# A pre-norm layer on eight cores: four weight sums made ahead in three stages, earlier transform bursts, and evictions between sums

### What is the reference?

```python
# x: (2, 4096, 2048) f32; each core owns 1024 tokens and reads the 4096 of its batch
h = layernorm(x)
qf, kf = h @ Wq.T, h @ Wk.T                  # rank 64; the scores of all 16 heads are equal
attn = softmax(qf @ kf.T)
x = x + (attn @ (h @ Wv.T)) @ Wo.T           # Wv, Wo: 2048 x 2048
h = layernorm(x)
hidden = silu(h @ W1.T) * (h @ W3.T)         # W1, W3: 8192 x 2048
hidden = fwht(hidden)                        # Hadamard transform of 8192, over sqrt(8192)
out = x + hidden @ W2.T                      # W2: 2048 x 8192
```

### Which lines change?

- All four sums (T4 too) are made ahead. GpSimd makes 16 units during attention, in buffer sets of `T_SETS` (three sets for units 0 to 8, two for 9 to 15), and issues a load after the next unit's sums; VectorE makes 8 units after attention (loads between those of the value weights, in four sets) and 8 during the gate products. `cast_b21`, `w2_scratch` and `w_diff` are gone; B21 of the first use is loaded from the f32 input.
- ScalarE's wait for the stores is split: copy 8 of the first half waits for set 2, copies 0 and 8 of the second half for sets 1 and 0.
- Bursts 0 to 3 run inside the last two gate and up products; of the later ones ScalarE takes 3 of 4 evictions every second time.
- In the down products the evictions of a finished sum stand between the preparations of the next; the last two quads of the last sum run tile by tile.

```diff
-STREAM = [(o, blk, q) for o in range(2)
-          for blks in (("b11",), ("b21",), ("t2",), ("t1",), ("t3",), ("b22",), ("b21", "t2"))
-          for q in range(NQ) for blk in blks]
-SLOT_OF = [s for o in range(2) for s in range(7) for n in range(16 if s == 6 else 8)]
-NT_A = 18
+BLOCKS = ("b11", "b21", "t2", "t1", "t3", "b22", "t4")
+STREAM = [(o, s, q) for o in range(2) for s in range(7) for q in range(NQ)]
+T_SETS = [0, 1, 2] * 3 + [0, 1, 0, 1, 0, 1, 0] + [4, 5, 6, 7] * 2 + [3] * 8
+NT_A = 16
+NT_V = 24
 NT = 32
...
+        tb = [[carve(R2 + off * KB + 2 * k * KB, BF16, 1024) for k in range(4)] for off in (8, 0, 24)]
         tb.append([carve(off, BF16, 1024) for off in (R3 + 8 * KB, R0 + 110 * KB, R0 + 118 * KB)])
+        tb += [[carve(R1 + (8 * i + 2 * k) * KB, BF16, 1024) for k in range(4)] for i in range(4)]
...
-        def burst_base(i):
-            return 4 if i < 16 else 0
+        def burst_banks(i):
+            return (2, 5, 6, 7) if i < 4 else (4, 5, 6, 7) if i < 16 else (0, 1, 2, 3)
+
+        def act_units(i):
+            return 3 if i >= 16 and i % 2 == 0 else 2
+
+        def act_count(i):
+            return sum(act_units(n) for n in range(i + 1))
+
+        def dve_count(i):
+            return 4 * (i + 1) - act_count(i)
...
             def load_t(u):
...
+                i = T_SETS[u]
+                if u < 2:
                     e.wait_ge(s_K, 28)
-                elif 3 <= u < NT_A:
-                    e.wait_ge(s_tst[i], 48 * (u // 3))
+                elif u == 2:
+                    e.wait_ge(s_K, 32)
                 elif u == NT_A:
+                    e.wait_ge(s_lred, 16)
+                elif t_turn(u) >= 1:
+                    e.wait_ge(s_tst[i], 64 * t_turn(u))
+                for k, src in enumerate((0, 1, 3, 2)):
+                    e.dma_start(out=tb[i][k], in_=t_part(w2H, u)[src, :, :]).then_inc(s_tld[i], 16)
+
+            def t_sums(u):
+                b11, b12, b22, b21 = tb[T_SETS[u]]
+                e.wait_ge(s_tld[T_SETS[u]], 64 * t_turn(u) + 64)
+                e.tensor_tensor(b11, b12, b11, ALU.subtract).then_inc(s_tb, 1)
+                e.tensor_tensor(b12, b22, b12, ALU.subtract).then_inc(s_tb, 1)
+                e.wait_ge(s_tb, 4 * u + 1)
+                e.tensor_tensor(b22, b22, b11, ALU.subtract).then_inc(s_tb, 1)
+                e.wait_ge(s_tb, 4 * u + 3)
+                e.tensor_tensor(b21, b21, b22, ALU.subtract).then_inc(s_tb, 1)
+
+            load_t(0)
+            load_t(1)
+            load_t(2)
+            for u in range(NT_A):
+                t_sums(u)
+                if u >= 1:
+                    later = [v for v in range(u + 1, NT_A) if T_SETS[v] == T_SETS[u - 1]]
+                    if later:
+                        load_t(later[0])
...
+                else:
+                    e.wait_ge(s_tst[3], 64 * n)
                 for k, src in enumerate((0, 1, 3)):
-                    e.dma_start(out=tb[i][k], in_=w2H[o, src, q, :, half * 1024:(half + 1) * 1024]
-                                ).then_inc(s_tld[i], 16)
-
...
+            def load_b21(n):
+                e.wait_ge(s_tst[3], 64 * n + 48)
+                e.dma_start(out=tb[3][0], in_=t_part(w2H, NT_V + n)[2, :, :]).then_inc(s_tld[3], 16)
...
@@ -314,16 +336,10 @@
             e.wait_ge(s_ST, 32)
             load_wv(0)
             load_wv(1)
-            for n in range(4):
-                cast_b21(n)
             e.wait_ge(s_ay, 20)
             load_wo(0)
-            cast_b21(4)
-            cast_b21(5)
             load_wo(1)
             e.wait_ge(s_ay, 24)
-            cast_b21(6)
...
@@ -334,6 +350,11 @@
                     e.wait_ge(s_ay, 32)
                 e.wait_ge(s_v, i - 3)
                 load_wv(i)
+                if i == 6:
+                    load_t(NT_A)
+                    load_t(NT_A + 1)
+                if 7 <= i <= 12:
+                    load_t(NT_A + i - 5)
...
+                if m >= 3 and m % 3 == 0 and (m - 3) // 3 < NT - NT_V:
+                    load_t3((m - 3) // 3)
...
@@ -352,29 +375,20 @@
                     e.wait_ge(s_lp, p_count(m - 2, 4))
                 e.dma_start(out=w3_sb[m % 2].rearrange("p a c q -> p (a c q)"),
                             in_=w3H[m, :, :]).then_inc(s_w3[m % 2], 16)
-                if m >= 3 and m % 2 == 1 and NT_A + (m - 3) // 2 < NT:
-                    load_t(NT_A + (m - 3) // 2)
-                if m % 4 == 2:
-                    cast_b21(8 + m // 4)
-            for n, (o, blk, q) in enumerate(STREAM):
+                if m >= 4 and m % 3 == 1 and (m - 4) // 3 < NT - NT_V:
+                    load_b21((m - 4) // 3)
...
-                    e.wait_ge(s_conv, 16 * 16)
                 if n == 16:
-                    for k in range(3):
-                        e.wait_ge(s_tst[k], 48 * (NT_A // 3))
-                    e.wait_ge(s_tst[3], 48 * (NT - NT_A))
+                    for i in range(8):
+                        e.wait_ge(s_tst[i], 64 * T_SETS.count(i))
                 if n >= 8:
-                    of, bf, qf_ = STREAM[n - 8]
-                    s = SLOT_OF[n - 8]
-                    if s == 6 and bf == "t2":
-                        e.wait_ge(s_w2t, 8 * of + qf_ + 1)
-                    else:
-                        e.wait_ge(s_quad, quad_count(of, s, qf_))
-                src = {"b11": w2H[o, 0, q, :, :], "b22": w2H[o, 3, q, :, :], "b21": w2_dram[o, q, :, :],
+                    e.wait_ge(s_quad, n - 7)
+                blk = BLOCKS[s]
+                src = {"b11": w2H[o, 0, q, :, :], "b21": w2H[o, 2, q, :, :], "b22": w2H[o, 3, q, :, :],
                        "t1": ws_dram[o, 0, q, :, :], "t3": ws_dram[o, 1, q, :, :],
-                       "t2": ws_dram[o, 2, q, :, :]}[blk]
+                       "t2": ws_dram[o, 2, q, :, :], "t4": ws_dram[o, 3, q, :, :]}[blk]
                 e.dma_start(out=w2_sb[n % 8].rearrange("p c o -> p (c o)"), in_=src).then_inc(s_w2[n % 8], 16)
...
             for u in range(NT_A):
-                store_t(u)
+                for k in range(4):
+                    store_t(u, k, s_tb, 4 * u + k + 1)
             e.wait_ge(s_ay, 32)
             for ic in range(3):
                 load_xb(ic)
+            for u in range(NT_A, NT_V):
+                for k in range(4):
+                    store_t(u, k, s_tbv, 4 * (u - NT_A) + k + 1)
+            for i in range(4, 8):
+                e.wait_ge(s_tst[i], 128)
...
-                if hf == 1:
-                    for k in range(3):
-                        e.wait_ge(s_tst[k], 48 * (NT_A // 3))
                 for dc in range(16):
+                    i = {(0, 8): 2, (1, 0): 1, (1, 8): 0}.get((hf, dc))
+                    if i is not None:
+                        e.wait_ge(s_tst[i], 64 * T_SETS.count(i))
...
-            for v in range(5, 8):
-                tail_silu(v)
...
-            for i in range(4):
-                h2_evict(i)
+                if act_units(i) == 3:
+                    e.activation(hp[i // 16][:, 2 * k + 1, :], bank[burst_banks(i)[3]], AF.Copy,
+                                 scale=FWHT_SCALE).then_inc(s_h2e, 1)
+
+            tail_silu(5)
+            tail_silu(6)
+            h2_evict(0)
+            h2_evict(1)
+            tail_silu(7)
+            h2_evict(2)
+            h2_evict(3)
...
+            for u in range(NT_A, NT_V):
+                b11, b12, b22, b21 = tb[T_SETS[u]]
+                n = 4 * (u - NT_A)
+                e.wait_ge(s_tld[T_SETS[u]], 64 * t_turn(u) + 64)
+                e.tensor_tensor(b11, b12, b11, ALU.subtract).then_inc(s_tbv, 1)
+                e.tensor_tensor(b12, b22, b12, ALU.subtract).then_inc(s_tbv, 1)
+                e.wait_ge(s_tbv, n + 1)
+                e.tensor_tensor(b22, b22, b11, ALU.subtract).then_inc(s_tbv, 1)
+                e.wait_ge(s_tbv, n + 3)
+                e.tensor_tensor(b21, b21, b22, ALU.subtract).then_inc(s_tbv, 1)
...
-                if m >= 3 and m % 2 == 1 and NT_A + (m - 3) // 2 < NT:
-                    t_sums(m)
+                if m >= 2 and m % 3 == 2 and (m - 2) // 3 < NT - NT_V:
+                    t_sums((m - 2) // 3)
+                if m >= 3 and m % 3 == 0 and (m - 3) // 3 < NT - NT_V:
+                    t4_sum((m - 3) // 3)
...
-            def w_diff(o, s, q):
-                nx, ny = stream_index(o, s, q, "b21"), stream_index(o, s, q, "t2")
-                e.wait_ge(s_w2[nx % 8], 16 * (nx // 8 + 1))
-                e.wait_ge(s_w2[ny % 8], 16 * (ny // 8 + 1))
-                e.tensor_tensor(w2_sb[nx % 8], w2_sb[nx % 8], w2_sb[ny % 8], ALU.subtract).then_inc(s_w2t, 1)
-
             def prepare(o, s, q):
-                if s == 6:
-                    w_diff(o, s, q)
...
+            def result(o, j, s, p, tc):
+                n = 16 * o + 4 * j + tc
+                if p == "p1":
+                    e.wait_ge(s_pc, 4 * o + tc + 1)
+                if p == "q":
+                    e.wait_ge(s_pq, 8 * o + tc + 1)
+                if p == "p5":
```

(187 more changed lines are left out.)

99 lines of the change are left out of this document (37 added, 62 removed).

### Where does the old version spend its time?

The page is one execution under the profiler, slowest core; times in us unless marked ns, Lnnn a source line. Parts: engine busy times, 40 slices in busy tenths (PEclk is TensorE's granted clock), DMA queues, the critical chain, the costliest instruction groups (busy, mean ns, idle before and its releaser), DMA issues.

```text
span 1961.6 us, 25955 instructions; the slowest of 8 cores (1932.1 to 1961.6 us)
## 1 busy us (share of the span) xinstructions
PE 1777.1 (91%) x9212; PEld 808.3 (41%) x9212; DVE 937.6 (48%) x1337; ACT 409.2 (21%) x681; POOL 321.2 (16%) x414
## 2 busy tenths in 40 slices
PE   5679995068999999999999999999999899999997
PEld 5544442023444434444444444444444334444443
DVE  7994605000004565666666666666642483431244
ACT  5752030010110012222222222222221330000000
POOL 4035555600000000000000000000010011121111
PEclk9989998579999999999999999999999999999999
DMA  9986676899625667788978897889888846897585
GB/s 157 157 120 94 105 102 118 126 135 173 113 43 151 177 145 135 140 132 139 159 142 131 135 163 137 134 138 150 138 148 109 268 143 188 192 227 231 188 192 183
DMA packets 124332, 292.22 MB, mean 149 GB/s; under 512 B 28592, under 2 KB 61360, under 8 KB 112560
## 3 DMA queue, kind: packets, MB, share of 16 engines
q0 software_dynamic: 61760, 201.35, 60.0%
q1 hardware_dynamic: 57520, 80.57, 16.1%
q10 hardware_dynamic: 4928, 8.65, 1.5%
HBM read 378.60 MB, written 58.72 MB: 223 GB/s over the span
## 4 chain that ended last, share of the span: by engine, by line
PE 72%; DMA 14%; POOL 5%; issue 4%; DVE 2%; another core or an unknown queue 1%; SPq 1%; ACT 0%; DVEq 0%; POOLq 0%; ACTq 0%
PE pp L1250 37%; PE pp L1412 16%; PE pp L1212 6%; PE pp L1197 5%; DMA ws_scratch<-lo 3%; DMA ws_scratch<-arena 3%; DMA arena<-wvH 3%; DMA arena<-xT 2%; DMA arena<-w2H 2%; POOL arena L294 2%; PE pp L1168 2%; PE pp L1364 1%; PE pp L1391 1%; DMA arena<-ws_scratch 1%; POOL arena L297 1%
## 5 line engine op out<-in xcount | busy, mean ns | idle before, releaser
L1250 PE MATMUL pp<-arena 128*128 128x512 bf16 x3360 | 738.7, 380 | 4.7 <-DVE arena L763 4.7
L1250 PEld LDWEIGHTS pp<-arena 128*128 128x128 bf16 x3360 | 324.6, 98 | 403.1 <-issue 22.4
L1412 PE MATMUL pp<-arena 128*128 128x512 bf16 x1792 | 399.5, 382 | 16.1 <-DVE arena L953 7.6
L1412 PEld LDWEIGHTS pp<-arena 128*128 128x128 bf16 x1792 | 172.8, 98 | 240.3 <-issue 42.8
L1168 PE MATMUL pp<-arena 128*128 128x512 bf16 x768 | 169.7, 382 | 87.7 <-ACT arena L539 87.7
L1168 PEld LDWEIGHTS pp<-arena 128*128 128x128 bf16 x768 | 74.8, 99 | 181.0 <-issue 94.0
L827 DVE TENSOR_TENSOR arena<-arena,pp 128x512 f32<-128x512 f32 x90 | 61.7, 685 | 125.0 <-PE pp L1250 125.0
L1197 PE MATMUL pp<-arena 128*128 128x512 bf16 x512 | 113.5, 385 | 8.2 <-DMA arena<-wvH 8.2
L1212 PE MATMUL pp<-arena 128*128 128x512 bf16 x512 | 110.7, 379 | 0.0
L805 DVE SCALAR_TENSOR_TENSOR arena<-pp,linv,arena 128x512 f32<-128x512 f32 x32 | 24.0, 750 | 180.8 <-PE pp L1212 180.8
L822 DVE TENSOR_TENSOR arena<-arena,pp 128x512 f32<-128x512 f32 x90 | 61.6, 684 | 85.3 <-PE pp L1250 85.1
(11 more groups left out here) (128 smaller groups left out, 1759.1 us busy)
## 6 DMA issues: line engine op xcount, KB each, us to landing
arena<-w1H POOLq DMA_DIRECT2D x32, 1024.0 KB, 12.0
arena<-w3H POOLq DMA_DIRECT2D x32, 1024.0 KB, 9.9
arena<-ws_scratch POOLq DMA_DIRECT2D x64, 512.0 KB, 4.2
arena<-w2H POOLq DMA_DIRECT2D x90, 256.0 KB, 9.8
ws_scratch<-arena SPq DMA_DIRECT2D x90, 256.0 KB, 6.8
arena<-xT POOLq DMA_DIRECT2D x32, 512.0 KB, 52.1
arena<-w2H POOLq DMA_DIRECT2D x32, 512.0 KB, 9.5
arena<-w_scratch POOLq DMA_DIRECT2D x32, 512.0 KB, 11.4
```

Of the source, the lines that this page charges most:

```text
L1250: mm = e.matmul(dst, wts[:, c, :], mov[:, c, :], start=(k in (1, 2, 5) and c == 0), stop=(c == 7), skip_group_check=True)
L1412: mm = e.matmul(bank[bank_set(o, s) + tc], src[:, tc * 128:(tc + 1) * 128], w2_sb[n % 8][:, c, :], start=(s in (0, 1, 2, 3) and k == 0), s ...
```

### What were the times without the change?

| what | value |
|---|---|
| median of three runs | 1946.42 us (1940.9 to 1950.72) |
| profiled execution: its own time | 1963.33 us |
| its span on the slowest core (core 1) | 1961.6 us |
| spans of the eight cores | 1932.1 to 1961.6 us, clocks 0.964 to 0.974 |
| TensorE matmul busy | 1777.1 us (91%), 9212 instructions |
| VectorE, ScalarE, GpSimd busy | 48%, 21%, 16% |
| first half's copies into `z_sb` (L539) | ninth at 204.77 us, thirteenth at 236.69 us, last at 258.73 us |
| last matmul run of the chain | from 1941.05 us, 12.22 us long |
| median landing of a 256 KB load of W2 / store of a sum | 9.8 us / 6.8 us |

### What did the forecast say?

It took attention's second-half copies, waiting for the stores of all 18 GpSimd units, to set the pace, not the matrix engine. Terms 33 + 6 - 10 + 12 = 41 us; 1946.4 - 41 = 1905 us, range 1880 to 1932.

### What happened to the run time?

Change in run time: +0.94%.

The changed kernel took 1965.87 us, median of four runs, against 1944.59 us for four of the kernel before. Executions in which one die ran at a lowered clock (one of the changed kernel, at 0.82; one of the kernel before in the later runs, at 0.92) are left out of the ratios and of what follows. The ratio is 1.0094, 95% interval 1.0063 to 1.0124: slower by 0.9%.

What follows compares the result with a forecast made beforehand.

Steps and rivals of the forecast that it cites:

- one term of the sum: Value products: eight units add 8 MB of loads to the queue bringing the value weights; charged 10 us.
- gaining 6 of the 8 us: Value products: most of the 8.20 us the matrix engine waited for value weights is gained, entered as 6.
- The attention part: Second half of attention: its copies wait for GpSimd's unit stores; faster units release them earlier, 33 us gained.
- unit 8 stored at 257 us: First attention half: with about 14 us of DMA per unit of four, unit 8 is stored near 257 us.
- a wait of about 20 us in the first half: Matrix engine stands about 20 us from 237, as the ninth copy waits for unit 8; ahead of an existing wait.
- unit 14 stored near 375: Attention: after two-buffer units of about 21 us each, unit 14 is stored near 375 us, against 406.
- 33 us gained: Attention: gain claimed from unit 14 being stored near 375 us, against 406.
- where 21 were forecast: Units 11 to 15, two buffers, load starting only after the previous unit's sums: about 21 us each.
- where 14 were: Attention: a unit of four sums wants about 14 us of the DMA engines, GpSimd about 12 us.
- the down products and the end 12 us: Weight difference gone, sums during bank emptying, last tiles emptied singly: 4 + 8 us of idle matrix time gained.
- two windows: Idle matrix time read as 9 us in 1512:1605 (bursts among chunks) and 13 us in 1900:1962.
- The slower outcome that the forecast considered: Attention: loads at 104 GB/s, 20 us per 2 MB unit, unit 14 near 440, about 1980 us; slower given 0.06.

### Why was the prediction wrong?

The forecast was 1905 us, 41 us less than before; measured were 1965.87, some 21 us more. The sign was wrong, by one term of the sum.

**The main cause: eight units of W2 sums moved into the value products, where their loads and stores filled the DMA engines that bring the value weights.** The forecast charged 10 us for the added loads and counted on gaining 6 of the 8 us that the value products had waited before. In fact the value products (the stage) went from 125.3 to 184.5 us on the median core. In the profiled core TensorE waited 57.7 us for value weights instead of 8.2; the other 14 us are slower matmuls. The granted clock was 0.78 in the mean of the stretch 480:589, part of it at the lower of the two levels of 1.2 and 2.4 GHz, where TensorE ran in groups of 32 matmuls with waits of 2.5 to 10.9 us between them; in the last 68 us of the stage before, which had no waits, it was 1.00. A mean matmul of the stage took 415 ns against 385. With the loads and stores of these eight units cut to an eighth and everything else kept, the stage took 124.9 us and the kernel 1899.12 us, 0.9764 of before.

**The step that failed** was to charge the added traffic by the loads alone, and without asking how full the DMA engines would be. From 381 us on they had 8 MB of output weights, 8 MB of value weights, 3 MB of x, 8 MB of W2 blocks and, not in the forecast at all, 8 MB of stored sums to move: 35 MB of 1024 x 1024 bytes, 36.7 million bytes. The trace of the kernel before had the rate of full DMA engines:

```profile
410.00:491.00 81.00, 72.80 (x332) 33.00 (x331) 0.18 (x1) 7.66 (x12) 2.12 (x4) 0.94 1.00 165
```

At 165 GB/s (window, busy times, then clock 0.94, DMA share 1.00, 165) that is an estimate of 222 us, to 603 us; measured, the engines stayed full from 381 to 594 us at 172 GB/s, and the value products ended at 611. They had to wait for nearly all of it, because the last three value weights stood in GpSimd's queue behind the loads of all eight units. Without the units' 16 MB it is 19 MB, and by the same estimate 121 us, to 502 us, which is over before TensorE needs the last weight. On the way, a value weight behind 1 or 2 MB of blocks comes 6 to 12 us late each time at this rate, against a lead of some 20 us in all. Two things act together here, the bytes on shared DMA engines and the place of the weights behind the blocks in one queue; that the bytes of the stores count, which go by another queue, was shown (with the stores alone cut the stage took 156.1 us), but no run kept the bytes and put the weights ahead of the blocks, so how much of the 59 us that would give back is open.

**Waits for stores in the issuing queue were not the main cause.** GpSimd waited 56.5 us for stores before it could issue loads, with value weights behind them, the same size as the loss. With buffers of their own for two of the units, all these waits were gone, the same bytes were moved, and the stage still took 176.7 us on the median core (162.4 to 186.6) and the kernel 1963.75. At most these waits are worth the 8 us of the median core, and about 20 on three of the cores.

**The attention part was right in mechanism and near in size.** The forecast: unit 8 stored at 257 us, a wait of about 20 us in the first half that costs nothing in the end, unit 14 stored near 375, 33 us gained. Measured on the profiled core: the copies behind unit 8 began at 260.76 us, TensorE waited 10.7 us there, and went on in the second half at 368.73 instead of 409.62; on the median core the value products began 33 us earlier. A unit with two buffer sets took 21.2 us in the mean of the last five (18.6 to 24.8) where 21 were forecast, and with three sets 13.9 in the mean (10.7 to 18.2), where 14 were. That TensorE waited 10.7 us and not 20 is no merit of the forecast: it came to that point 21 us later, as VectorE's normalisations had become slower (below), which was not foreseen and was hidden by the same wait.

**The end was mis-sized, to the good side.** The forecast gave the down products and the end 12 us; 22 were gained on the median core. In the profiled cores 15.4 us are idle time of the down products: 7.6 had been waits for the weight difference on VectorE, 2.6 for its sums of the hidden blocks behind the evictions, 2.4 for ScalarE's copies, 1.9 for loads. From the last matmul to the end of the span it was 8.3 us and is 3.3, since each tile is emptied while the next is computed. The forecast read these from two windows and left out 1605:1900, where TensorE was idle for 7.7 us more. This split is read from the waits; no part was run by itself.

**The slower outcome that the forecast considered** lay in attention (units of 20 us at 104 GB/s, 1980 us). That did not happen: with the wait for the store out of the loop the DMA engines gave 145 GB/s in 100:237, at a share of 1.01. The 104 GB/s had been a mean over pauses, 0.71 of the time busy. So the range was too narrow where the risk lay: it had no case in which the value stage lost more than a few us.

Sum of the stretches on the median core of the two profiled executions: -33 + 59 - 22 = +4. Over the other executions the median core lost some 12 us, so some of the 33 and 22 are the profiled execution's own; on the slowest cores, which make the time, it is +21.

### What carries over to other kernels?

Work that is taken out of one stage keeps its transfers: before moving it, add up for the stage that receives it all bytes, stores included, and divide by the rate seen with the DMA engines full, not by the idle share of the engines that compute. Here a stage with DMA engines 0.33 to 0.80 busy had room for 8 MB of stores with an eighth of the loads (nothing lost), not for 8 MB of loads with an eighth of the stores (31 us lost), and not for both (59 us); with both, a weight load took 36 us instead of 5. Full DMA engines alone are no loss: at a share of 0.97 and weights that landed in 12.6 us the stage was as short as before. And a long wait in an issuing queue points to a cause only if the DMA engines are idle meanwhile; take the wait away with the bytes kept before blaming it.

### What did the runs show of the hardware?

**VectorE slowed beside a busy GpSimd.** The 32 normalisations of the first attention half (one input, bf16, 128x2048) took 888 ns each in the mean before and 1733 after. The lines of the two kernels, without change of shape, by instruction group:

```profile
L684 DVE TENSOR_SCALAR arena<-arena,mv,rstd 128x2048 bf16<-128x2048 bf16 x32 | 26.2, 888 | 0.0
```

```profile
L708 DVE TENSOR_SCALAR arena<-arena,mv,rstd 128x2048 bf16<-128x2048 bf16 x32 | 53.2, 1733 | 0.0
```

The least duration is 0.8 us in both and so is the median; the largest went from 2.6 to 7.6 us, about three sums of GpSimd. GpSimd was busy 38.0 of 40 us in 130:170 after (18.31 and 19.69 us in the two halves), 26.1 before, of which 14.0 were one stalled issue (below). This is read from the two traces; no run changed GpSimd's work alone. TensorE waited 11.7 us for these normalisations and began the next part about 21 us later, which here cost nothing, as the units were waited for anyway.

The Trainium skill, page "SBUF — State Buffer", section "SBUF: two separate sides", says that VectorE, in some of its modes or with two inputs from SBUF, and GpSimd share a pair of ports under an exclusive lock, held for a whole instruction by whichever comes first, and not a divided bandwidth. This trace agrees: most instructions kept their 0.8 us, and a few took the length of one or more of GpSimd's sums of 2.1 us on top.

**The kernel before shows the other side of it.** There GpSimd came to issue three loads at 139.78 us, in the middle of VectorE's run of normalisations (129.76 to 152.61 us), and the three issues took 14.0 us; the next three took 1.6. On all eight cores it was 14 to 16 us, until VectorE was done. The DMA engines had run empty meanwhile (share 0.00, 1 GB/s):

```profile
139.78 14.00 POOL L288 DMA_DIRECT2D arena<-w2H  x3 [7.97 <-DMA ws_scratch<-arena]
```

```profile
140.00:153.00 13.00, 13.00 (x62) 5.87 (x61) 12.61 (x18) 6.14 (x6) 13.00 (x2) 1.00 0.00 1
```

So before, VectorE kept its pace and GpSimd's issues stood still; after, GpSimd kept its pace and VectorE's 32 instructions took 27 us longer. Before, GpSimd's units were what the second half of attention waited for, so the stall of some 12 us may be part of the 33 us that the change gained there; no run sets it apart.

**Stores and casting loads weigh differently.** Eight MB of stores from the queue of SyncE beside the value weights cost nothing in the stage, 8 MB of f32 to bf16 loads 31 us. In 170 us of the changed kernel SyncE's queue, with the stores and x, moved 11.54 MB in 20.2% of the DMA engines' time, GpSimd's, with the casting loads, 17.40 MB in 77.7%: about 340 and 130 GB/s of engine time. With the loads cut to an eighth it was 17.03 MB in 35.8% (stores and loads of x) and 12.24 MB in 45.0%: about 280 and 160 GB/s. The bytes counted are those written, 256 KB for a block of 128 x 1024 in bf16; its source in f32 is twice as large.

The Trainium skill, page "DMA: Bandwidth & Descriptors", section "Issuing engines are not separate DMA queues", says that transfers of all issuing engines run on the same 16 DMA engines and interleave. This case agrees: the stores were issued by SyncE and the weights by GpSimd, and cutting the stores alone brought the weights' landing from 35.8 to 31.4 us and the stage from 184.5 to 156.1.
